# A second fixed pair of score banks, a last weighted sum by query tiles, and tokens turned in groups of three, in the attention of image 1

### What does this kernel compute?

```python
t = _to_tokens(x)                                   # (2, 2304, 128)
q, k, v = jnp.split(_ln_t(t) @ w_qkv, 3, axis=-1)   # 8 heads of 128
scores = jnp.einsum('bhid,bhjd->bhij', q, k) * d ** (-0.5)
A = jax.nn.softmax(scores, axis=-1)
z = jnp.einsum('bhij,bhjd->bhid', A, v)
t = t + z.transpose(0, 2, 1, 3).reshape(B, N, h * d) @ w_out + b_out
```

### What does the change do?

The key blocks are exponentiated in three jobs instead of four: blocks 1 and 2, blocks 3 and 4 (768 columns over two banks), and block 0. Banks 0 and 1 belong to blocks 1 and 2, banks 2 and 3 to blocks 3 and 4, and block 0 alternates between banks 4 and 5. The tokens are turned by six groups of three tiles instead of two groups of nine, with at most two groups on their way, and projections and scores wait for the groups that they read. The weighted sum of the last block is done for 128 queries at a time, all 18 key tiles, each waiting for the turned weights of its own queries only.

```diff
-JOBS = [(1, 2), (4,), (0,), (3,)]
+JOBS = [(1, 2), (3, 4), (0,)]
...
 def score_ring():
-    free = [(b, 0) for b in range(2, SBANKS)]
     banks, needs = [], []
     for n in range(NU):
-        single = [free.pop(0) for _ in range(3)]
-        pair = (n - 1) * NJ + 1 if n else 0
-        at = [single[0], (0, pair), (1, pair), single[1], single[2]]
-        banks += [b for b, _ in at]
-        needs += [x for _, x in at]
-        free += [(at[job[0]][0], n * NJ + e + 1) for e, job in enumerate(JOBS) if len(job) == 1]
+        first, second = ((n - 1) * NJ + 1, (n - 1) * NJ + 2) if n else (0, 0)
+        alone = (n - 2) * NJ + 3 if n >= 2 else 0
+        banks += [4 + n % 2, 0, 1, 2, 3]
+        needs += [alone, first, first, second, second]
     return banks, needs
...
-            for j in range(2):
-                sp.wait_ge(hi_in, NC // 2 * (j + 1))
-                turn_tokens(xT_hi, tok_hi, j).then_inc(turned[j], 16)
-                sp.wait_ge(tok_in, NC * (j + 1))
-                turn_tokens(xT_lo, tok_lo, j).then_inc(turned[j], 16)
+            for j in range(NQ):
+                if j >= 2:
+                    sp.wait_ge(turned[j % 2], 32 * (j // 2))
+                sp.wait_ge(hi_in, j + 1)
+                turn_tokens(xT_hi, tok_hi, j).then_inc(turned[j % 2], 16)
+                sp.wait_ge(tok_in, 2 * (j + 1))
+                turn_tokens(xT_lo, tok_lo, j).then_inc(turned[j % 2], 16)
...
+            def turned_to(j):
+                for g in range(max(j - 1, 0), j + 1):
+                    pe.wait_ge(turned[g % 2], 32 * (g // 2 + 1))
...
                 if F < NC:
-                    pe.wait_ge(turned[F // TC], 32)
+                    turned_to(F)
...
-                if k == 2:
-                    pe.wait_ge(turned[1], 32)
+                if k < NK:
+                    turned_to((hi - 1) // W)
...
+            def last_sum(i):
+                pe.wait_ge(pT_hi_in[i], 16 * NF)
+                pe.wait_ge(pT_lo_in[i], 16 * NF)
+                if i == 0:
+                    pe.wait_ge(z_in, NF - 1)
+                at, F = slice(i * P, (i + 1) * P), NF - 1
+                for kt in range(NT):
+                    hi, lo, o = pT_hi[:, F % 2, kt, at], pT_lo[:, F % 2, kt, at], pvps[:, at]
+                    nc.tensor.matmul(o, tok_hi[:, kt, :], hi, start=kt == 0, stop=False)
+                    nc.tensor.matmul(o, tok_hi[:, kt, :], lo, start=False, stop=False)
+                    mm = nc.tensor.matmul(o, tok_lo[:, kt, :], hi, start=False, stop=kt == NT - 1)
+                if i == TC - 1:
+                    mm.then_inc(pv_done, 1)
...
                 F, part = divmod(n - BEHIND, TC)
                 if not 0 <= F < NF:
                     return
+                if F == NF - 1:
+                    if first == 0:
+                        last_sum(part)
+                    return
...
-                        src = sps[:, bank:bank + 2, :].rearrange("p a c -> p (a c)")
+                        src = sps[:, bank:bank + 2, :].rearrange("p a c -> p (a c)")[:, 0:hi - lo]
```

More of the change, by code:

```diff
@@ L1510, in turn_tokens @@
             def turn_tokens(to, of, j):
-                nine = slice(NT // 2 * j, NT // 2 * (j + 1))
                 return sp.dma_start_transpose(
-                    to[:, L // 2 * j:L // 2 * (j + 1)].rearrange("p (r t) -> p r t", r=NT // 2),
-                    of[:, nine, :].rearrange("p r c -> p (r c)"))
-            for j in range(2):
-                sp.wait_ge(hi_in, NC // 2 * (j + 1))
-                turn_tokens(xT_hi, tok_hi, j).then_inc(turned[j], 16)
-                sp.wait_ge(tok_in, NC * (j + 1))
-                turn_tokens(xT_lo, tok_lo, j).then_inc(turned[j], 16)
+                    to[:, j * W:(j + 1) * W].rearrange("p (r t) -> p r t", r=TC),
+                    of[:, three(j), :].rearrange("p r c -> p (r c)"))
+            for j in range(NQ):
[5 more added lines that the diff above has]
+                turn_tokens(xT_lo, tok_lo, j).then_inc(turned[j % 2], 16)
             for n in range(NU):
```

### What does the profiler show before the change?

The page is one execution under the profiler, slowest core; times in us unless marked ns, Lnnn a source line. Parts: engine busy times, 40 slices in busy tenths (PEclk is TensorE's granted clock), DMA queues, the critical chain, the costliest instruction groups (busy, mean ns, idle before and its releaser), DMA issues. The chain is left out here.

```text
span 2844.0 us, 46817 instructions
## 1 busy us (share of the span) xinstructions
PE 2616.4 (92%) x14560; PEld 1391.7 (49%) x14560; DVE 2399.8 (84%) x4580; ACT 2165.4 (76%) x4261; POOL 2337.8 (82%) x1948
## 2 busy tenths in 40 slices
PE   4777888779999999999999999799999999999989
PEld 2222222345555555555555555455555555555544
DVE  7999999978989999999999997688777777777756
ACT  7455454459999999999999998677777777777746
POOL 2799999849999999999999899577777777777747
PEclk8999999989999999999999999899999999999999
DMA  3666656335555555555555553599999999999960
GB/s 149 179 172 182 159 154 161 123 96 133 134 129 133 130 130 134 128 133 134 134 131 133 128 133 90 98 174 172 187 185 186 185 186 186 187 185 184 187 118 34
DMA packets 745402, 419.13 MB, mean 147 GB/s; under 512 B 689857, under 2 KB 701121, under 8 KB 744002
## 3 DMA queue, kind: packets, MB, share of 16 engines
q1 hardware_dynamic: 745154, 416.15, 68.0%
HBM read 239.12 MB, written 5.90 MB: 86 GB/s over the span
## 5 line engine op out<-in xcount | busy, mean ns | idle before, releaser
L1410 POOL TENSOR_TENSOR p_lo<-p,p_hi 128x768 f16<-128x768 f32 x432 | 711.8, 1648 | 95.6 <-ACT p L1227 95.4
L1701 ACT ACTIVATE p_rows<-s_ps,max_neg,escale 128x1024 f32<-128x1024 f32 (+1 forms) x576 | 483.7, 840 | 244.9 <-DVE max_neg L1723 242.3
L1883 POOL TENSOR_TENSOR u<-p_rows,xt 128x512 f16<-128x512 f32 (+2 forms) x384 | 478.9, 1279 | 130.2 <-DVE xt L1748 130.2
L1226 ACT ACTIVATE p_hi<-s_ps,escale 128x384 f16<-128x384 f32 x864 | 513.6, 594 | 65.5 <-PE s_ps L1008 53.9
L1713 DVE TENSOR_REDUCE max_parts<-s_ps 128x1 f32<-128x512 f32 (+1 forms) x720 | 431.1, 634 | 143.3 <-PE s_ps L1603 139.2
L1298 DVE TENSOR_REDUCE max_parts<-max_ps 128x1 f32<-128x384 f32 x864 | 468.3, 547 | 95.0 <-PE max_ps L1022 77.6
L1227 ACT ACTIVATE p<-s_ps,escale 128x384 f32<-128x384 f32 x864 | 513.4, 594 | 0.0
L1392 POOL TENSOR_TENSOR ch<-h,xt 128x384 f32<-128x384 f32 x384 | 385.1, 1003 | 4.5 <-issue 4.4
L711 POOL TENSOR_TENSOR ch<-h,c_sb 128x512 f32<-128x512 f32 (+1 forms) x320 | 363.1, 1164 | 10.6 <-DVE h L684 6.6
L1253 DVE TENSOR_TENSOR_SCAN h<-da,state,dbx 128x384 f32<-128x384 f32 x320 | 321.1, 1004 | 5.8 <-ACT da L1135 3.8
L1883 POOL TENSOR_TENSOR ur<-p_rows,xt 128x1024 f16<-128x1024 f32 x192 | 240.0, 1282 | 88.7 <-DVE xt L1748 88.1
(11 more groups left out here) (291 smaller groups left out, 5362.2 us busy)
## 6 DMA issues: line engine op xcount, KB each, us to landing
rows<-rows_dram SPq DMA_DIRECT2D x384, 384.0 KB, 5.1
dx_rows<-rows_dram SPq DMA_DIRECT2D x256, 256.0 KB, 4.2
dx_rows<-rows_dram SPq DMA_DIRECT2D x64, 128.0 KB, 3.0
pick<-in_pick SPq DMA_DIRECT2D x4, 1024.0 KB
xin<-in_xin SPq DMA_DIRECT2D x2, 1152.0 KB, 6.2
xres<-in_xin SPq DMA_DIRECT2D x2, 1152.0 KB, 6.8
pT_hi<-xt SPq DMA_TRANSPOSE x144, 4.8
out<-out_sb SPq DMA_DIRECT2D x8, 256.0 KB, 2.0
```

The lines of the kernel that those rows point to most:

```text
L1226: nc.scalar.activation(p_hi[:, n % PR, j, :], src, ACT.Exp, scale=sc).then_inc(exp_hi, 1)
L1410: nc.gpsimd.tensor_tensor(p_lo[:, n % PR], p32[:, n % PR], p_hi[:, n % PR], ALU.subtract).then_inc(lo_in, 1)
L1701: nc.scalar.activation(to_32, src, ACT.Exp, scale=head(T), bias=mneg[:, n % 2:n % 2 + 1]).then_inc(exp_in, 1)
L1883: nc.gpsimd.tensor_tensor(p_lo[n % PH][:, lo:hi], p32[:, k % PX, 0:hi - lo], p_hi[:, n % PH, lo:hi], ALU.subtract).then_inc(lo_in, 1)
```

### What were the times without the change?

| | before |
|---|---|
| median of 3 runs | 2841.61 us |
| the profiled execution: its time, its span | 2845.75 us, 2844.0 us |
| mean granted clock of TensorE, as a share of full speed | 0.976 |
| busy: TensorE, VectorE, GpSimd, ScalarE | 92%, 84%, 82%, 76% |
| image 1's attention in the trace, first projection to last weighted sum | from about 1802 us to beyond 2751 us |

### Did it help?

About level: a run takes 0.39% less time than it did.

| | before | after |
|---|---|---|
| median | 2841.61 us (7 runs, 2837.3 to 2844.6) | 2830.99 us (7 runs, 2823.6 to 2835.68) |
| ratio | | 0.9961, 95% interval 0.9947 to 0.9974 |
| the profiled execution: its time, its span | 2845.75 us, 2844.0 us | 2826.87 us, 2825.1 us |
| first token addition of the stage (GpSimd) | 1792.37 us | 1786.37 us |

The account below looks back on a forecast made before the run. TensorE was taken to set the steady pace, losing time to waits for ScalarE. Gains of 10 (middle), 2 (first units), 2 (start) and 4 us (end) sum to 18 us, discounted to 17: 2825 us, range 2814 to 2837 us.

Parts of the forecast that it names:

- The middle: Twelfth to 141st unit: five ScalarE passes instead of seven free block 0's bank some 0.5 us earlier; 10 us gained.
- The end: 141st unit to last output addition: two thirds of the last sum fit into TensorE's idle time; 4 us gained.
- The start: First token addition to first exponential: smaller pieces bring first projection forward, last scores still need last tokens; 2 us gained.
- The first units: First to twelfth unit: before weighted sums fill TensorE, these follow ScalarE and gain about 2 us.
- The way to slower that was named: Blocks 3, 4 await the 768-wide pair, stalling TensorE 0.15 us a unit; narrow sum gains nothing: about 2855 us; slower 0.06.

### Why was the prediction right, and where it missed?

The kernel took 2831.0 us where 2825 us was forecast, 10.6 us less than before instead of 17; the direction and the range held. The main cause of the gain is two-fold: ScalarE's five passes to a unit instead of seven (8 us in the middle) and the last weighted sum by query tiles (7 us at the end). The start gave 2.0 us of it back, by the turning in groups of three, and the first units 1.9 us, mostly on a lower clock. Two of the four terms thus came out with the wrong sign; that the total lies in the range is partly luck, as the end gave 3.4 us more than was counted.

**The middle, forecast 10 us, measured 7.9 us (830.57 to 822.64).** The forecast said that five passes instead of seven free the bank of key block 0 half a microsecond earlier, and that TensorE's waits for it go. That is shown. From the first to the end of the last pass a unit took 4.80 us (2326.17 to 2330.97 us) before and 4.31 us (2325.80 to 2330.11 us) after; the forecast's 5.5 and 4.8 us add up durations that overlap, but its half microsecond is right. With the jobs and banks alone on the kernel before, the middle took 822.4 us; with all of the change but seven passes again, 830.8 us. The size was off by a wait that the forecast left out: the bank wait and the wait for the turned lower half of the weights fall one after the other in the same unit of a block, and part of the first became the second (over 740 us the first went from 20.7 to 3.5 us by the weight loads, the second from 2.4 to 10.6 us). With most of GpSimd's work on one key block left out, the second wait went too, and the middle fell to 814.2 us.

**The end, forecast 4 us, measured 7.4 us (43.70 to 36.34).** The forecast saw that two thirds of the last sum fit into the idle 5.66 us, but took off for weight loads between narrow matmuls. They cost 0.3 us at most: 128-wide matmuls followed every 0.056 us, 384-wide ones every 0.162 us. And as TensorE no longer idled, the sum also didn't start on the lower clock, where the first 11 of the 54 wide matmuls had taken 0.32 us each instead of 0.16 us (11 x 0.16 = 1.7 us). Idle time and clock add up to 7.4 us. This is the term that was sized too small.

**The start, forecast 2 us faster, measured 2.0 us slower (18.60 to 20.60).** This step failed. It followed the first projection, which smaller pieces do bring forward (from 9.3 to 4.7 us after the first token addition), and counted the last tokens as landing as early as before or earlier. A transpose holds SyncE's queue for 1.2 to 1.4 us whether it turns three, six or nine tiles, so twelve of them need 15 us, more than the 11.7 us in which the tokens are made; TensorE waited 3.08 us for the last tokens, and the last scores of the first unit came later. With the tokens turned by nines, as before, and the rest of the change the start took 18.7 us, by sixes 17.1 us, by threes 19.8 to 20.6 us in four kernels.

**The first units, forecast 2 us faster, measured 1.9 us slower (74.15 to 76.08).** This step failed too: it let these units follow ScalarE's total and put TensorE's clock at nothing. From the start of one unit's exponentials to the next (us):

| | 1st | 2nd | 3rd | 4th | 5th | 6th to 11th |
|---|---|---|---|---|---|---|
| before | 4.96 | 5.25 | 6.25 | 6.60 | 10.30 | 40.79 |
| after | 6.76 | 5.39 | 5.63 | 5.46 | 12.41 | 40.43 |
| the jobs and the last sum, tokens by nines | 5.38 | 5.38 | 5.63 | 5.47 | 12.86 | 40.47 |
| the jobs alone, tokens by nines | 5.38 | 5.38 | 5.63 | 5.47 | 11.08 | 40.46 |

The first two units follow a loop: the exponential of the second pair frees banks 2 and 3, then come the scores of key blocks 3 and 4, then the maximum, then the next unit's exponential. Before, the last block in that loop waited for a job that ended later but had only 256 columns to compute; now both blocks wait for the 768-wide pair. With that pair in twice as many passes, 0.49 us longer, a unit took 5.87 us instead of 5.38 us. With the tokens by nines the third and fourth units gained more (1.8 us) than these two lost (0.6 us), the fourth partly because its clock before was 0.74. The longer first unit after (6.76 us) came with TensorE on its lower clock (0.50 from 1805 to 1810 us, after it had waited 3.08 us for the last tokens).

The largest loss is in the fifth interval, where the first weighted sum begins after a wait for the turned lower half (2.05 us before, 2.22 us after). It holds the same 44 matmuls before and after, at a mean granted clock of 0.83 and of 0.72, a mix of both levels (columns as in the windows above):

```profile
1834.03:1844.33 10.30, 8.81 (x44) 5.24 (x45) 4.08 (x10) 4.79 (x7) 5.26 (x6) 0.83 0.96 179
1830.21:1842.62 12.41, 10.47 (x44) 5.87 (x45) 4.08 (x10) 4.31 (x5) 7.20 (x5) 0.72 0.84 158
```

In the two kernels whose clock stayed at 1.00 there, the turning by threes alone and the change with seven passes, these matmuls were busy 7.1 us and the interval took 8.85 and 8.45 us. The two kernels by nines in the table have the same code there, and their 73.4 and 75.2 us differ by this interval alone (0.85 and 0.73). What decides on the clock in it no run shows, so of the stretch only the 1.4 us of the first unit goes with the turning, and that in three of the four kernels by threes: with seven passes the first unit lost nothing.

**The way to slower that was named**, blocks 3 and 4 waiting for the second pair, does exist, but only in those first units. Once weighted sums fill TensorE, the waits for any exponential are 3.5 us by the weight loads over 740 us. The price given for it, 2855 us, does not follow from its terms: 0.15 us in each of 144 units is 21.6 us, which makes 2849 us with the other three gains kept and 2863 us without them.

One thing stays open: with the tokens by sixes the timed runs gave a ratio of 0.9924 (0.9905 to 0.9943), some 10 us better than the change as made, and the start accounts for 3.5 us of it, the first unit, at a clock of 1.00, for another 1.4 us.

### What carries over to other kernels?

Before a transfer is cut into pieces so that its first part comes earlier, multiply the pieces by what one holds its queue for: if that exceeds the time in which the data is made, the last piece comes later, and it is the last piece that the following stage waits for. When a wait is taken away, look at what the same engine waits for next in the same round, since the gain ends there. A tail in which an engine idles and then starts on a lower clock is worth more than its idle time (here 7.4 us for 5.66 us).

### What did the runs show of the hardware?

- A DMA transpose of f16 tiles held SyncE's queue for 1.20 to 1.42 us, for three, six or nine tiles of 128 x 128 alike; one of 18 tiles held it for 2.4 to 3.8 us, with a median of 2.7 us.
- Matmuls of 128 columns in f16, each with its own weight load, followed every 0.056 us at the upper clock, as 384-wide ones do every 0.162 us. The Trainium skill, "TensorE: Matmul & The Clock Gate", section "Back-to-back issue gap", has N / 2.4 + 2.5 ns for an isolated one, 55.8 ns at 128 columns; the trace agrees with 56 ns. The same section has about 81 ns for a sustained stream of weight loads and matmuls of 128 columns; here the stream of 162 ran at 56 ns, and the measurement decides.
- A single wait of TensorE of 2.12 us in the middle of a dense stretch was followed by a time on the lower clock: the two windows of 10 us show 0.82 and 0.84, a mix of both levels, and the nine units there took 4 to 5 us longer than in the other kernels. A wait of 2.27 us at the first weighted sum, in the kernel with the turning by threes alone, was followed by a clock of 1.00.
